# A layer's sums over keys in three single-pass matmuls instead of one in float32, and half of the next weights loaded a stage later

## The chip, the cores and the metric

The kernel runs on one Trainium2 chip, on all 8 of its cores. Each core has five engines that run their own instruction queues and meet by semaphores: TensorE (PE, matmuls; its weight loads are listed as PEld), VectorE (DVE), ScalarE (ACT), GpSimd (POOL) and SyncE (SP, which issues the DMAs). SBUF is the memory on the core, PSUM the eight banks that PE writes. The time is device microseconds of the slowest core; the cores don't talk to each other.

## The reference

Two transformer layers over 2048 tokens of 128 features, each an attention and a mixture of experts with a layer norm behind it. The change lies in the second layer's attention (16 heads of 64, causal) and touches the loading for the experts behind it (32 experts of 96 hidden units, 4 chosen, and a shared one of 256).

```python
def _L1_attn_ref(x, wq, wk, wv, wo):
    q, k, v = (proj(wq), proj(wk), proj(wv))          # [b, 16, s, 64]
    scores = jnp.einsum('bhqd,bhkd->bhqk', q, k) * scale
    scores = jnp.where(causal, scores, -jnp.inf)
    probs = jax.nn.softmax(scores, axis=-1)
    out = jnp.einsum('bhqk,bhkd->bhqd', probs, v)
    return jnp.einsum('bse,he->bsh', out, wo)         # after the heads are joined

def _L1_ffn_ref(...):
    ...
    act = jax.nn.silu(g) * u
    eo = jnp.einsum('tei,eih->teh', act, w_down)
    routed = jnp.einsum('te,teh->th', combine, eo)
    sh = jax.nn.silu(x @ sh_gate) * (x @ sh_up) @ sh_down
    sh = sh * jax.nn.sigmoid(x @ sh_gate_w)
    return (routed + sh).reshape(orig_shape)
...
x = _layernorm(x + _L1_attn_ref(...), axis=-1)
x = _layernorm(x + _L1_ffn_ref(...), axis=-1)
```

## The kernel before

Every core computes the first layer for all tokens, and of the second layer only its own 16 of each 128 tokens, 256 in all. Four stages follow each other, each a block in which the five engines have their own programs: `layer0_attention`, `layer0_experts`, `layer1_attention`, `layer1_experts`. A block begins when all engines are through the one before.

In `layer1_attention` the value matrix is not applied to the tokens first. The kernel sums the tokens themselves, weighted by the exponentials (x times probabilities, "sums over keys"), and multiplies by the value and output matrices at the end. The work goes by units: a unit is one tile of 128 keys against one chunk of 512 columns, which are two token tiles of 16 own tokens in 16 heads each (the last tile of a chunk has 256 columns). There are 72 units in 8 turns, turn m having 2(m+1) of them (the first two turns are swapped). For a unit u:

- PE computes the scores as a product of split parts. `product` (L797 to L801) makes three matmuls of hi x hi, hi x lo and lo x hi, where hi is a value rounded to the type fp32r, which PE takes in a single pass, and lo the rest. A fourth matmul (L1329) adds the shift by the row's maximum, and in the last two units of a turn a fifth (L1332) the mask. Three PSUM banks take turns for the scores.
- ACT takes the exponential into `probs`, one of 5 buffers (L1395).
- POOL adds `probs` to the turn's running total (L1262 the first, L1265 the others).
- PE adds the sums over keys of that unit into the turn's bank, in one float32 matmul (L1342), two units behind the scores (`SUMS_BEHIND1`).

Ahead of a turn its row maxima are needed. PE computes the scores once more by rows (L1305, L1307), DVE takes their maxima (L1427), up to two a unit, in two alternating banks, and then the peak and the shift (L1432, L1440). At the end of a turn, PE sums the total over the partitions (the denominator, L1350), DVE takes its reciprocal (L1447) and multiplies the turn's sums by it (the mix, L1451). `layer1_steps` writes the order of all these steps out by hand; PE and DVE walk through the same list, each taking the kinds of steps that it has, so the order of each queue is fixed.

The last stage's weights, 26 tiles of 128 x 512, are loaded by SP in two halves of 13 at the start of the attention (`Experts1Weights.sync`, L1171), and POOL rounds their owner columns to fp32r after unit 30 (L1177). In `layer1_experts` PE makes two float32 matmuls a tile for gate and up (L1548, L1549), ACT a silu and a copy (L1593, L1594) into four buffers, POOL their product (L1534), and DVE weighs it by the gates. The gates' own splitting stands in ACT's queue behind its tenth tile (L774), and PE does nothing past tile 9 before them.

## Time and profile before

| | |
|---|---|
| three timed runs | 791.12 us median (791.1 to 791.57) |
| the profiled execution, slowest core's span | 788.4 us (the eight cores 781.1 to 788.4) |
| what lies around that span, by the median | 2.7 us |
| PE busy | 708.2 us, 90% |
| DVE busy | 498.9 us, 63% |
| ACT busy | 451.3 us, 57% |
| POOL busy | 273.4 us, 35% |
| mean granted TensorE clock, core 2 | 0.939 of 2.4 GHz |

Times are in us from the start of the profiled core's span (core 2), unless marked ns. An engine's share over the whole span mixes stages with different limits, so the rows below are read by stretch. The profiled execution's own time isn't given apart from its span; the three timed runs are. The clock is given as the share of full speed that TensorE was granted: 1.00 is 2.4 GHz, 0.50 is 1.2 GHz.

### The profile page before, as it was taken

How to read it: one execution, taken by the hardware profiler on the slowest of the kernel's cores; microseconds unless marked ns; L12 is line 12 of the kernel's file. 1: busy time of each engine (PE TensorE's matmuls, PEld its weight loads, DVE VectorE, ACT ScalarE, POOL GpSimd, SP SyncE). 2: the span in 40 equal slices, each digit the busy share in tenths (PEclk: the TensorE clock that was granted, in tenths of full speed). 3: DMA queues.
4: the chain of work that ended last, by engine and by line, in shares of the span. 5: the costliest groups of instructions: out<-in, count | busy, mean ns of one | idle time of the engine just before them, and what ended most of it. 6: DMA issues, size and time to landing. Idle time of an engine off the chain costs nothing. (4 is left out here: it accounts for less than half of the span.)

```text
span 788.4 us, 10725 instructions; the slowest of 8 cores (781.1 to 788.4 us)
## 1 busy us (share of the span) xinstructions
PE 708.2 (90%) x3560; PEld 476.4 (60%) x3560; DVE 498.9 (63%) x1220; ACT 451.3 (57%) x870; POOL 273.4 (35%) x288
## 2 busy tenths in 40 slices
PE   5696999999999884999999999977899999999796
PEld 1564555656666544787778778755455455445585
DVE  5078667857899636778888888675556554221323
ACT  2643478568566664899999999763122222222552
POOL 5000223322334442224444344220144464554252
PEclk9868899999999996899999999976799999999899
DMA  4211000200200002300001000027000000000000
GB/s 92 54 21 34 0 1 1 55 2 2 54 2 1 2 2 77 91 4 26 31 30 32 31 30 1 1 84 264 1 0 1 0 1 0 1 0 1 1 0 8
DMA packets 11562, 20.50 MB, mean 26 GB/s; under 512 B 882, under 2 KB 6388, under 8 KB 10996
## 3 DMA queue, kind: packets, MB, share of 16 engines
q1 hardware_dynamic: 11508, 19.82, 9.1%
q8 instruction: 29, 0.48, 0.3%
q14 instruction: 25, 0.20, 0.1%
HBM read 15.49 MB, written 0.13 MB: 20 GB/s over the span
## 5 line engine op out<-in xcount | busy, mean ns | idle before, releaser
L599 DVE CUSTOM_DVE_ANT_0 ps<-ps,const 128x384 f32<-128x384 f32 (+1 forms) x256 | 133.5, 563 | 33.8 <-PE ps L450 32.9
L1005 DVE TENSOR_TENSOR f_hid_lo<-f_hid,f_hid_hi 128x512 fp32r<-128x512 f32 x128 | 128.4, 1036 | 32.8 <-ACT f_hid_hi L975 32.8
L559 ACT ACTIVATE a_probs<-ps 128x384 f32<-128x384 f32 (+1 forms) x256 | 109.3, 482 | 68.4 <-PE ps L468 67.4
L1395 ACT ACTIVATE a_probs<-ps 128x512 f32<-128x512 f32 x72 | 41.3, 573 | 142.1 <-PE ps L1329 110.3
L1265 POOL TENSOR_TENSOR a_total<-a_total,a_probs 128x512 f32<-128x512 f32 (+1 forms) x64 | 77.3, 1207 | 80.0 <-ACT a_probs L1395 79.8
L468 PE MATMUL ps<-a_q_st,a_k_own 128*128 128x384 f32 (+1 forms) x256 | 93.6, 387 | 5.0 <-DVE a_row_max L599 5.0
L450 PE MATMUL ps<-a_k_own,a_q_st 128*128 128x384 f32 (+1 forms) x256 | 89.8, 373 | 9.2 <-DMA a_k_own<-a_k_st 4.3
L970 ACT ACTIVATE f_hid<-ps,f_w 128x512 f32<-128x512 f32 x128 | 86.4, 675 | 5.2 <-PE ps L801 3.9
L390 POOL TENSOR_SCALAR_AFFINE_SELECT a_probs<-a_probs 128x512 f32<-128x512 f32 x60 | 39.6, 660 | 135.0 <-ACT a_probs L559 135.0
L881 POOL TENSOR_TENSOR f_yT<-f_yT,f_gated 128x512 f32<-128x512 f32 x32 | 43.2, 1351 | 123.7 <-DVE f_gated L1017 123.7
L975 ACT ACTIVATE f_hid_hi<-f_hid 128x512 fp32r<-128x512 f32 x128 | 81.0, 633 | 6.0
L1427 DVE TENSOR_REDUCE a_row_max<-ps 128x1 f32<-128x512 f32 (+3 forms) x80 | 47.6, 607 | 49.4 <-PE ps L1305 31.3
L1342 PE MATMUL ps<-a_probs,x 128*128 128x512 f32 (+1 forms) x144 | 74.1, 599 | 0.0
L468 PEld LDWEIGHTS ps<-a_q_st,a_k_own 128*128 128x128 f32 x256 | 47.9, 192 | 38.2 <-ACT a_probs L559 26.0
L450 PEld LDWEIGHTS ps<-a_k_own,a_q_st 128*128 128x128 f32 x256 | 49.8, 199 | 22.9 <-ACT a_vT L529 6.9
L394 POOL TENSOR_SCALAR_AFFINE_SELECT a_probs<-a_probs 128x512 f32<-128x512 f32 x60 | 38.7, 646 | 71.7 <-ACT a_probs L559 71.7
L484 PE MATMUL ps<-a_probs,a_v_pv 128*32 128x256 f32 (+2 forms) x704 | 53.6, 402 | 3.9 <-POOL a_probs L394 2.7
L799 PE MATMUL ps<-f_hid_hi,f_w_hi 128*128 128x512 f32 x128 | 51.0, 398 | 3.7 <-DVE f_hid_lo L1005 3.6
L1447 DVE RECIPROCAL a_rec<-ps 128x512 f32<-128x512 f32 x8 | 26.9, 3357 | 42.0 <-PE ps L1350 42.0
L799 PE MATMUL ps<-f_x_hi,f_w_hi 128*128 128x512 f32 x128 | 51.1, 399 | 1.3 <-ACTq L955 1.0
L800 PE MATMUL ps<-f_x_lo,f_w_hi 128*128 128x512 f32 x128 | 50.6, 395 | 0.0
L801 PE MATMUL ps<-f_x_hi,f_w_lo 128*128 128x512 f32 x128 | 50.6, 395 | 0.0
(219 smaller groups left out, 1391.1 us busy)
## 6 DMA issues: line engine op xcount, KB each, us to landing
f_w<-in_ffn SPq DMA_DIRECT2D x2, 3328.0 KB, 20.0
f_w<-in_ffn SPq DMA_DIRECT2D x8, 578.5 KB, 3.9
a_k_own<-a_k_st SPq DMA_DIRECT2D x16, 256.0 KB, 4.1
x<-in_x SPq DMA_DIRECT2D x4, 256.0 KB, 7.7
const<-in_const SPq DMA_DIRECT2D x1, 557.5 KB
a_wq<-in_wq SPq DMA_DIRECT2D x1, 512.0 KB, 9.5
a_wk<-in_wk SPq DMA_DIRECT2D x1, 512.0 KB, 10.6
a_wv<-in_wv SPq DMA_DIRECT2D x1, 512.0 KB, 10.4
```

The lines of the kernel that those rows point to most:

```text
L450: nc.tensor.matmul(bank[:, 0:(hi_t - lo + 1) * P], q_st[:, g % QB0, t * P:(t + 1) * P], k_own[:, b, a, lo * P:(hi_t + 1) * P], start=True, ...
L468: nc.tensor.matmul(ps[:, score_bank(u), (lo - kb + 1) * P:(hi_t - kb + 2) * P], k_own[:, b, a, kb * P:(kb + 1) * P], q_st[:, g % QB0, lo * ...
L484: last = nc.tensor.matmul(ps[quadrant(a), OUT_BANK + o % 2, u % TB * P:(v % TB + 1) * P], v_pv[:, b, kb, a, :], probs[:, (g * T + kb) % PB ...
L559: nc.scalar.activation(probs[:, (g * T + kb) % PB0, a, cols], ps[:, score_bank(u), cols], ACT.Exp, scale=SCALE0).then_inc(s_exp, 1)
L599: nc.vector.tensor_tensor_reduce(out=sc, in0=sc, in1=chip.const[:, CONST_MASK + (lo - t + 1) * P:CONST_MASK + (hi_t - t + 2) * P], scale=1 ...
L799: nc.tensor.matmul(out, w_hi, x_hi, start=start, stop=False, **kw)
L800: nc.tensor.matmul(out, w_hi, x_lo, start=False, stop=False, **kw)
L970: nc.scalar.activation(hid[:, k, f, :], ps[:, f, :], ACT.Gelu_apprx_tanh, bias=w[:, b, E0_B1 + f:E0_B1 + f + 1]).then_inc(s_hid, 1)
L975: nc.scalar.activation(hid_hi[:, k, f, :], hid[:, k, f, :], ACT.Copy).then_inc(s_hi, 1)
L1005: nc.vector.tensor_tensor(hid_lo[:, k, f, :], hid[:, k, f, :], hid_hi[:, k, f, :].bitcast(F32), ALU.subtract).then_inc(s_lo, 1)
L1265: nc.gpsimd.tensor_tensor(sums, sums, probs[:, u % NPB, lo:], ALU.add).then_inc(s_total, 1)
L1342: nc.tensor.matmul(ps[:, MIX_BANK + m % 2, lo:], chip.x[:, kt, :], probs[:, n % NPB, lo:], start=kt == 0, stop=n == last_unit(m), skip_gro ...
```

## The change

The probabilities are split as the scores' operands are. ACT takes each exponential twice from the same bank, once into `probs` in float32 and once into `p_hi` in fp32r, DVE subtracts one from the other into `p_lo`, and PE multiplies with `product` by the split tokens `row_hi` and `row_lo`, which POOL makes at the stage's start. DVE's new step "low" stands in the list behind the scores of the next unit. POOL's totals still come from `probs`. The new buffers take SBUF, so the second half of the last stage's weights now gets its tile, and its DMA, only in the last stage; POOL rounds its owner columns ahead of its fifth product there.

```diff
@@ layer1_steps
         steps.append(("scores", u))
+        if u:
+            steps.append(("low", u - 1))
...
+    steps.append(("low", len(UNITS1) - 1))
     steps += [("sums", u) for u in range(len(UNITS1) - SUMS_BEHIND1, len(UNITS1))]
@@ Experts1Weights
-        for n in range(self.LOADS):
-            sp.dma_start(self.units[:, self.load(n), :], io["ffn1"][self.load(n)].rearrange("f p c -> p f c")).then_inc(self.s_units[n], 16)
+        sp.dma_start(self.early[:, :, :], io["ffn1"][self.load(0)].rearrange("f p c -> p f c")).then_inc(self.s_units[0], 16)
+
+    def sync_late(self, sp):
+        sp.dma_start(self.late[:, :, :], self.chip.io["ffn1"][self.load(1)].rearrange("f p c -> p f c")).then_inc(self.s_units[1], 16)
...
+    def gpsimd_late(self, pool):
+
+        pool.wait_ge(self.s_units[1], 16)
+        self.chip.nc.gpsimd.tensor_copy(self.late_owner[:, :, :], self.late[:, :, E1_OWNER:E1_DOWN]).then_inc(self.s_owners, 1)
@@ layer1_attention, gpsimd
+                for c in range(NC):
+                    tiles = slice(c * TB, (c + 1) * TB)
+                    nc.gpsimd.tensor_copy(row_hi[:, tiles, :], chip.x[:, tiles, :]).then_inc(s_rhi, 1)
+                    pool.wait_ge(s_rhi, c + 1)
+                    nc.gpsimd.tensor_tensor(row_lo[:, tiles, :], chip.x[:, tiles, :], row_hi[:, tiles, :].bitcast(F32), ALU.subtract).then_inc(s_rlo, 1)
@@ layer1_attention, tensor
                         if n >= SCORE_BANKS:
-                            pe.wait_ge(s_exp, n + 1 - SCORE_BANKS)
+                            pe.wait_ge(s_phi, n + 1 - SCORE_BANKS)
...
-                        pe.wait_ge(s_exp, n + 1)
+                        pe.wait_ge(s_plo, n + 1)
+                        if kt % TB == 0:
+                            pe.wait_ge(s_rlo, kt // TB + 1)
...
-                        nc.tensor.matmul(ps[:, MIX_BANK + m % 2, lo:], chip.x[:, kt, :], probs[:, n % NPB, lo:], start=kt == 0,
-                                         stop=n == last_unit(m), skip_group_check=True).then_inc(s_pv, 1)
+                        product(nc, ps[:, MIX_BANK + m % 2, lo:], row_hi[:, kt, :], row_lo[:, kt, :], p_hi[:, n % NPB, lo:], p_lo[:, n % NPB, lo:],
+                                start=kt == 0, stop=n == last_unit(m), skip_group_check=True).then_inc(s_pv, 1)
@@ layer1_attention, scalar
                     nc.scalar.activation(probs[:, u % NPB, lo:], ps[:, SCORE_BANK + u % SCORE_BANKS, lo:], ACT.Exp, scale=SCALE1).then_inc(s_exp, 1)
+                    nc.scalar.activation(p_hi[:, u % NPB, lo:], ps[:, SCORE_BANK + u % SCORE_BANKS, lo:], ACT.Exp, scale=SCALE1).then_inc(s_phi, 1)
@@ layer1_attention, vector
+                    elif what == "low":
+                        lo, _ = columns(n)
+                        dve.wait_ge(s_phi, n + 1)
+                        nc.vector.tensor_tensor(p_lo[:, n % NPB, lo:], probs[:, n % NPB, lo:], p_hi[:, n % NPB, lo:].bitcast(F32), ALU.subtract).then_inc(s_plo, 1)
@@ layer1_experts
+            @block.sync
+            def _(sp):
+                weights.sync_late(sp)
+
             @block.gpsimd
             def _(pool):
                 gates.gpsimd(pool)
                 for f in range(FT1):
+                    if f == OWNERS_BEFORE:
+                        weights.gpsimd_late(pool)
                     pool.wait_ge(s_up_sb, f + 1)
...
-                        pe.wait_ge(weights.s_owners, weights.LOADS)
+                        pe.wait_ge(weights.s_owners, 1)
```

`OWNERS_BEFORE` is 4; the weigh step of tile 13 waits for the second owner cast.

PE's queue, in the late units of the attention, from one unit's shift matmul to the next one's. Before:

```order
L1329 MATMUL ps<-a_shift,a_ones_bf 128x512
L1342 MATMUL ps<-a_probs,x 128x512
L799 MATMUL ps<-a_qk_hi,a_x_hi 128x512
L800 MATMUL ps<-a_qk_lo,a_x_hi 128x512
L801 MATMUL ps<-a_qk_hi,a_x_lo 128x512
```

And after:

```order
L1357 MATMUL ps<-a_shift,a_ones_bf 128x512
L799 MATMUL ps<-a_p_hi,a_row_hi 128x512
L800 MATMUL ps<-a_p_lo,a_row_hi 128x512
L801 MATMUL ps<-a_p_hi,a_row_lo 128x512
L799 MATMUL ps<-a_qk_hi,a_x_hi 128x512
L800 MATMUL ps<-a_qk_lo,a_x_hi 128x512
L801 MATMUL ps<-a_qk_hi,a_x_lo 128x512
```

The one sum became three matmuls at the same place; nothing else moved on PE.

DVE's queue around the reciprocal of the fourth turn (unit 22), with maxima (`a_row_max`), peak (`a_neg_max`), shift, reciprocal (`a_rec`) and mix (`a_mixed`). Before:

```order
L1447 RECIPROCAL a_rec<-ps 128x512
L1451 TENSOR_TENSOR a_mixed<-ps,a_rec 128x512
L1427 TENSOR_REDUCE a_row_max<-ps 128x1 x3
L1432 TENSOR_REDUCE a_neg_max<-a_row_max 128x4
L1440 TENSOR_TENSOR a_shift<-ps,const 4x512
```

And after:

```order
L1477 TENSOR_TENSOR a_p_lo<-a_probs,a_p_hi 128x512
L1482 RECIPROCAL a_rec<-ps 128x512
L1486 TENSOR_TENSOR a_mixed<-ps,a_rec 128x512
L1477 TENSOR_TENSOR a_p_lo<-a_probs,a_p_hi 128x512
L1458 TENSOR_REDUCE a_row_max<-ps 128x1 x2
L1477 TENSOR_TENSOR a_p_lo<-a_probs,a_p_hi 128x512
L1458 TENSOR_REDUCE a_row_max<-ps 128x1
L1463 TENSOR_REDUCE a_neg_max<-a_row_max 128x4
L1477 TENSOR_TENSOR a_p_lo<-a_probs,a_p_hi 128x512
L1471 TENSOR_TENSOR a_shift<-ps,const 4x512
```

A subtraction stands between the maxima of every two units, and the first one behind a reciprocal stands behind the mix too.

POOL's queue in the last stage, from the gates' memset on. Before:

```order
L761 MEMSET f_gates 128x256
L1534 TENSOR_TENSOR f_prod<-f_up,f_silu 128x256 x26
L1528 UNCONDITIONAL_BRANCH
```

And after:

```order
L761 MEMSET f_gates 128x256
L1577 TENSOR_TENSOR f_prod<-f_up,f_silu 128x256 x4
L1197 CAST f_late_owner<-f_w_late 128x1664
L1577 TENSOR_TENSOR f_prod<-f_up,f_silu 128x256 x22
L1565 UNCONDITIONAL_BRANCH
```

The cast of the late half, with its wait for the DMA, stands ahead of POOL's fifth product of 26.

## Rows read from the trace of the kernel before

**Rows 1.** Windows: start and end, length; busy us by engine, PEclk, DMA share, GB/s.

```profile
539.10:561.40 22.30, 19.37 (x58) 10.45 (x58) 9.55 (x22) 2.81 (x6) 3.86 (x4) 0.62 0.39 142
561.40:630.40 69.00, 66.07 (x228) 34.34 (x227) 42.49 (x54) 14.63 (x26) 28.30 (x26) 0.98 0.00 1
630.40:724.30 93.90, 93.49 (x297) 46.26 (x298) 29.42 (x35) 24.44 (x42) 52.98 (x44) 1.00 0.00 1
```

**Rows 2.** Timeline, one late unit: start, us, engine, what, idle before and releaser.

```profile
702.11 1.13 PE L1342 MATMUL ps<-a_probs,x 128*128 128x512 f32 x2
702.21 0.60 ACT L1395 ACTIVATE a_probs<-ps 128x512 f32<-128x512 f32 x1 [1.47 <-PE ps L1329]
...
702.89 1.28 POOL L1265 TENSOR_TENSOR a_total<-a_total,a_probs 128x512 f32<-128x512 f32 x1 [0.79 <-ACT a_probs L1395]
...
703.30 0.39 PE L800 MATMUL ps<-a_qk_lo,a_x_hi 128*128 128x512 f32 x1
...
703.53 0.40 PE L801 MATMUL ps<-a_qk_hi,a_x_lo 128*128 128x512 f32 x1
...
704.17 0.70 PE L1342 MATMUL ps<-a_probs,x 128*128 128x512 f32 x1
```

**Rows 3.** Groups of DVE, 561.4 to 630.4: busy us, mean ns, idle before.

```profile
L1427 DVE TENSOR_REDUCE a_row_max<-ps 128x1 f32<-128x512 f32 (+3 forms) x39 | 24.1, 627 | 16.5 <-PE ps L1305 11.3 <-PE ps L1307 5.1
L1447 DVE RECIPROCAL a_rec<-ps 128x512 f32<-128x512 f32 x4 | 13.4, 3357 | 5.7 <-PE ps L1350 5.7
L1451 DVE TENSOR_TENSOR a_mixed<-ps,a_rec 128x512 f32<-128x512 f32 x4 | 2.8, 689 | 0.3
```

**Rows 4.** Timeline of the first layer's experts, POOL and DVE.

```profile
340.62 0.69 DVE L1005 TENSOR_TENSOR f_hid_lo<-f_hid,f_hid_hi 128x512 fp32r<-128x512 f32 x1 [0.55 <-ACT f_hid_hi L975]
...
358.63 1.29 POOL L881 TENSOR_TENSOR f_yT<-f_yT,f_gated 128x512 f32<-128x512 f32 x1 [4.21 <-DVE f_gated L1017]
...
358.92 1.55 DVE L1005 TENSOR_TENSOR f_hid_lo<-f_hid,f_hid_hi 128x512 fp32r<-128x512 f32 x1 [0.43 <-ACT f_hid_hi L975]
...
361.56 3.00 POOL L870 TENSOR_TENSOR f_w_lo<-f_w,f_w_hi 128x1152 fp32r<-128x1152 f32 x1
...
361.95 3.17 DVE L1005 TENSOR_TENSOR f_hid_lo<-f_hid,f_hid_hi 128x512 fp32r<-128x512 f32 x1
```

**Rows 5.** Timeline, an early reciprocal and the pause of PE behind it.

```profile
564.74 3.36 DVE L1447 RECIPROCAL a_rec<-ps 128x512 f32<-128x512 f32 x1 [1.14 <-PE ps L1350]
...
568.70 0.80 PE L1305 MATMUL ps<-a_x_hi,a_qk_hi 128*128 128x512 f32 x1 [2.02 <-DVE a_row_max L1427]
```

**Rows 6.** Windows behind that pause; PEclk is the third number from the end.

```profile
568.00:570.00 2.00, 1.30 (x2) 0.83 (x3) 2.00 (x5) 0.00 (x0) 0.00 (x0) 0.64 0.00 0
570.00:572.00 2.00, 2.00 (x5) 0.91 (x4) 0.50 (x2) 0.00 (x0) 0.00 (x0) 0.50 0.03 8
```

**Rows 7.** Timeline of the last stage, POOL, ACT and PE.

```profile
738.48 0.32 POOL L761 MEMSET f_gates<- 128x256 f32 x1 [14.63 <-POOLq L1459]
...
750.74 0.38 ACT L1593 ACTIVATE f_silu<-ps 128x256 f32<-128x256 f32 x1 [0.36 <-PE ps L1549]
...
753.11 0.70 PE L1548 MATMUL ps<-y,f_w 128*128 128x256 f32 x2 [1.32 <-DVE f_gateT L786]
...
755.01 0.73 POOL L1534 TENSOR_TENSOR f_prod<-f_up,f_silu 128x256 f32<-128x256 f32 x1 [1.95 <-ACT f_up L1594]
```

**Rows 8.** DMA issues: KB each, us to landing; and the two big loads apart.

```profile
f_w<-in_ffn SPq DMA_DIRECT2D x2, 3328.0 KB, 20.0
f_w<-in_ffn SPq DMA_DIRECT2D x8, 578.5 KB, 3.9
...
L1171 SPq DMA_DIRECT2D f_w<-in_ffn x2: 428/1465/2502, 524.1 to 524.6; - x2
...
DMA to landing us min/median/max: 15.7/20.0/24.4
```

**Rows 9.** Groups of POOL, 620 to 640: the owner casts.

```profile
L1177 POOL CAST f_owner<-f_w 128x1664 fp32r<-128x1664 f32 x2 | 3.1, 1576 | 0.0
```

More of the change, by code:

```diff
@@ L1158, in __init__, with rest, unit, owners @@
         self.router = sb("w_router", [P, N1 + 1])
-        self.units = sb("w", [P, FT1, E1_COLS])
-        self.owner = sb("owner", [P, FT1, P], F32R)
+        self.early, self.late = sb("w_early", [P, self.PER, E1_COLS]), None
+        self.owner = sb("owner", [P, self.PER, P], F32R)
+        self.late_owner = None
         self.s_router, self.s_owners = chip.sem("f1_load"), chip.sem("f1_owners")
         self.s_units = [chip.sem(f"f1_w{n}") for n in range(self.LOADS)]
+    def rest(self, ctx):
+        sb = lambda name, shape, dt=F32: ctx.enter_context(self.chip.nc.sbuf_tensor("f1_" + name, shape, dt))
+        self.late, self.late_owner = sb("w_late", [P, FT1 - self.PER, E1_COLS]), sb("late_owner", [P, FT1 - self.PER, P], F32R)
+    def unit(self, f, lo, hi):
+        return (self.early if f < self.PER else self.late)[:, f % self.PER, lo:hi]
+    def owners(self, f):
+        return (self.owner if f < self.PER else self.late_owner)[:, f % self.PER, :]
     def load(self, n):
@@ L1169, in sync @@
         sp.dma_start(self.router[:, :], io["router1"]).then_inc(self.s_router, 16)
-        for n in range(self.LOADS):
-            sp.dma_start(self.units[:, self.load(n), :], io["ffn1"][self.load(n)].rearrange("f p c -> p f c")).then_inc(self.s_units[n], 16)
+        sp.dma_start(self.early[:, :, :], io["ffn1"][self.load(0)].rearrange("f p c -> p f c")).then_inc(self.s_units[0], 16)
+    def sync_late(self, sp):
+        sp.dma_start(self.late[:, :, :], self.chip.io["ffn1"][self.load(1)].rearrange("f p c -> p f c")).then_inc(self.s_units[1], 16)
     def gpsimd(self, pool):
-        for n in range(self.LOADS):
-            pool.wait_ge(self.s_units[n], 16)
-            self.chip.nc.gpsimd.tensor_copy(self.owner[:, self.load(n), :], self.units[:, self.load(n), E1_OWNER:E1_DOWN]).then_inc(self.s_owners, 1)
+        pool.wait_ge(self.s_units[0], 16)
+        self.chip.nc.gpsimd.tensor_copy(self.owner[:, :, :], self.early[:, :, E1_OWNER:E1_DOWN]).then_inc(self.s_owners, 1)
+    def gpsimd_late(self, pool):
+        pool.wait_ge(self.s_units[1], 16)
+        self.chip.nc.gpsimd.tensor_copy(self.late_owner[:, :, :], self.late[:, :, E1_OWNER:E1_DOWN]).then_inc(self.s_owners, 1)
 def layer1_attention(chip, weights, later):
@@ L1202, in layer1_attention @@
         probs = sb("a1_probs", [P, NPB, BANK])
+        p_hi, p_lo = sb("a1_p_hi", [P, NPB, BANK], F32R), sb("a1_p_lo", [P, NPB, BANK], F32R)
+        row_hi, row_lo = sb("a1_row_hi", [P, T, E], F32R), sb("a1_row_lo", [P, T, E], F32R)
         total = sb("a1_total", [P, 2, BANK])
@@ L1514, in layer1_experts @@
         gates = Gates(chip, ctx, "f1", 6, TQ)
-        w = weights.units
+        weights.rest(ctx)
+        w = weights.unit
+        OWNERS_BEFORE = 4
         UPS, AHEAD_UP = 4, 10
@@ L1547, in first_products @@
                         pe.wait_ge(s_up_sb, f - 1)
-                    nc.tensor.matmul(ps[:, GATE_BANK + f % 2, 0:SQ], w[:, f, E1_GATE:E1_UP], chip.xT_own[:, :], start=True, stop=True)
-                    nc.tensor.matmul(ps[:, UP_BANK + f % 2, 0:SQ], w[:, f, E1_UP:E1_OWNER], chip.xT_own[:, :], start=True, stop=True).then_inc(s_up, 1)
+                    nc.tensor.matmul(ps[:, GATE_BANK + f % 2, 0:SQ], w(f, E1_GATE, E1_UP), chip.xT_own[:, :], start=True, stop=True)
+                    nc.tensor.matmul(ps[:, UP_BANK + f % 2, 0:SQ], w(f, E1_UP, E1_OWNER), chip.xT_own[:, :], start=True, stop=True).then_inc(s_up, 1)
                 def weigh(f):
@@ L1554, in weigh @@
                         pe.wait_ge(s_hid, f - 1)
-                    nc.tensor.matmul(ps[:, OWNER_BANK + f % 2, 0:SQ], weights.owner[:, f, :], gates.gT[:, :], start=True, stop=True).then_inc(s_owner, 1)
+                    if f == weights.PER:
+                        pe.wait_ge(weights.s_owners, 2)
+                    nc.tensor.matmul(ps[:, OWNER_BANK + f % 2, 0:SQ], weights.owners(f), gates.gT[:, :], start=True, stop=True).then_inc(s_owner, 1)
                 def down(f):
                     pe.wait_ge(s_hid, f + 1)
-                    nc.tensor.matmul(ps[:, SUM_BANK, 0:SQ], w[:, f, E1_DOWN:E1_COLS], hid[:, f % 3, :], start=False, stop=f == FT1 - 1,
+                    nc.tensor.matmul(ps[:, SUM_BANK, 0:SQ], w(f, E1_DOWN, E1_COLS), hid[:, f % 3, :], start=False, stop=f == FT1 - 1,
                                      skip_group_check=True).then_inc(s_down, 1)
```

1 line of the change is left out of this document (added).

## The prediction

> **What bounds the kernel now.** I read the busy shares by stretch first, then one period of the steady loop in the timeline, then the DVE groups. The second layer's attention runs from about 539 to 724 us. In its early stretch (units 4 to 29, where row maxima are still being made) PE is busy 66.07 of 69.00 us and DVE 42.49; in its late stretch (units 30 to 71) PE 93.49 of 93.90 and DVE 29.42 [rows 1]. PE is the bound there, and ACT and POOL follow it. One late period shows how: the float32 sum starts at 702.11, the next at 704.17, so a unit costs 2.06 us of PE; ACT's exp takes 0.60 and POOL's running total 1.28, after which POOL waits for the next exp [rows 2]. So a shorter PE stream would pay, if nothing else fills the 2.06 us.
>
> **PE.** The float32 sum and the first of the three split products behind it take 703.30 - 702.11 = 1.19 us, and a single-pass product starts 0.23 after the one before it (703.30 to 703.53) [rows 2]. So the float32 sum costs 0.96 and its three replacements 3 x 0.23 = 0.69: 0.27 saved for 512 columns, and I take 0.10 for 256. The early stretch has 22 wide and 4 narrow units, 6.3 us; the late one 39 and 3, 10.8 us. PE alone would need 62.7 and 83.1 us.
>
> **DVE and the hold.** Each unit adds a subtraction on DVE with both inputs in SBUF. The same kind (L1005) takes 0.69 us alone; so the early stretch gains 22 x 0.69 + 4 x 0.42 (an estimate by width) = 16.9 us of DVE work. Beside its 42.49 [rows 1] that is 59.4. DVE also waits for PE ahead of each reciprocal, 5.7 us over 4 of them [rows 3], of which I keep 5: 64.4 us, already more than PE's 62.7. And 0.69 is the price without company. When POOL had started its add at 358.63 for 1.29 us, L1005 at 358.92 took 1.55; behind POOL's 3.00 us from 361.56 it took 3.17. Both times it ends about 0.55 after POOL does [rows 4]. So the subtraction is held through POOL's whole instruction. In the changed loop POOL's total and ACT's second exp are released by the same first exp: the second exp is over 0.60 later, when POOL is halfway through its 1.28 [rows 2]. The subtraction is then ready inside the hold. It costs 0 to 1.55 - 0.69 = 0.86 more; I take half, 0.43, because a DVE that is behind comes sometimes to a free POOL. 26 x 0.43 = 11.2, so the early stretch is 75.6 us on DVE (64.4 to 86.8): +6.6 us (-4.6 to +17.8). There the bound moves from PE to DVE, as DVE's order has two row maxima, the subtraction and every reciprocal in one queue.
>
> The Trainium skill, SBUF — State Buffer, Who interferes with whom, states it as a rule: a VectorE instruction with two SBUF inputs contends with a GpSimd instruction that reads SBUF, and the second to issue waits for the first to finish. The two stretched rows agree with it; by it alone every subtraction that comes ready during a total is held to its end.
>
> **The reciprocals.** DVE is away 3.36 us for one, then 0.69 for the mix [rows 3, 5], and now the next subtraction and maximum stand behind both. Behind a denominator PE has its sums (0.69), a unit of 2.06 - 0.27 = 1.79 and the next scores (2.06 - 0.96 = 1.1 at most) before it needs them, some 3.6 us; DVE needs 0.2 + 3.36 + 0.69 + 0.69 = 4.9 for the subtraction alone, 5.6 with a maximum (0.63 on average [rows 3]), 6.4 with a hold. So PE stands still 1.3 to 2.8 us. Before, it stands in the same way once, 2.02 us at 568.70 [rows 5], and TensorE's granted clock then fell: 0.64 and 0.50 in the four us behind it, with PE busy 1.30 and 2.00 [rows 6]. That lost 0.36 x 1.30 + 0.50 x 2.00 = 1.5 us of its work. A late turn's reciprocal so costs 1.3 to 4.3; I take 2.5. In the early stretch the stalls are inside DVE's sum. The late stretch has three with units behind them: 83.1 + 7.5, and 0.7 (a narrow exp and a narrow subtraction, an estimate) for the last unit's second exp and subtraction, which now stand ahead of the last sums. 91.3 us, -2.6 (PE alone with three short stalls 88.0, -5.9; with three long ones and 1.5 us of waits for held subtractions 98.2, +4.3).
>
> **What hides.** ACT's second exp: 0.60 more in a period of 1.79, beside 0.60, and the score bank is needed three units later. The split of x (8 instructions) runs on POOL before the first exp. It can hold back DVE's own splits of the transposed x, 0 to 1.5 us; the first sums run in a stretch whose mean clock is 0.62 [rows 1] and save up to 1 us more for it. I set the two against each other: 0 (-1 to +1.5).
>
> **The last stage.** Half of the weights are now asked for when its block begins, 738.48 in this trace by POOL's memset [rows 7]. Before, both halves were in flight together: issued at 524.1 and 524.6, landed 15.7 and 24.4 later, so all 6656 KB by 549.0, 24.9 us after the first issue; 578.5 KB took 3.9 [rows 8]. The rate between them is (6656 - 578.5) / (24.9 - 3.9) = 289 KB per us, and 3328 KB take 3.9 + 2749.5 / 289 = 13.4 us (at least 11.5, from the 9.2 between the two landings with 2.3 ahead of it; at most 15.7). They land at 751.9. PE needs them only for unit 13, but POOL waits for them ahead of its fifth product: cast 1.58 us [rows 9], product 0.73, 0.07 of handing over, so ACT, which has four buffers, can start the ninth silu at 754.3 instead of 750.74 [rows 7]. That is 3.5 us late (1.6 to 5.8), and the gates, which ACT splits after its tenth unit, are as late. PE's pause there grows from 1.32 us [rows 7] to 4.8, longer than the 2.02 that brought the clock down above: 1.5 us more, or 0 if it doesn't fall. Together +5.0 (+1.6 to +7.3). Without the load and cast in attention POOL saves 1.58 us once, beside other work.
>
> The Trainium skill, TensorE: Matmul & The Clock Gate, HAM oscillation, says of thin matmuls that pauses between bursts throttle PE again, so that each burst starts slow. The fall behind the 2.02 us pause agrees with it; the 1.5 us is this trace's.
>
> **Sum.** 0 + 6.6 - 2.6 + 5.0 = +9.0 us. It is made against the profiled span of 788.4 us, slowest of eight cores; the timed runs have a median of 791.12, 2.7 more, which I take to stay. 791.1 + 9.0 = 800.1.
>
> **Rivals.**
> A, faster: DVE keeps up. The subtraction slips between POOL's totals, early stretch 64.4 (-4.6), late 88.0 (-5.9), lead -1, last stage still +5.0: 784.6. For it: DVE is busy only 42.49 of 69.00 and 29.42 of 93.90 now. Against it: the order puts the subtraction where POOL is in the middle of a total, and 64.4 leaves nothing for that. It decides below 0.1 us of hold per unit. 18%.
> B, no change: a hold of 0.22 per unit (early +1.0), late stretch -4, last stage +3: 791.1. 10%.
> C, much slower: every subtraction waits the whole hold (+17.8), every late reciprocal costs its long stall (+4.3), lead +1.5, load at its upper bound (+7.3): 822. This is what the rule of the SBUF page gives if DVE and POOL fall into step. For it: both are released by one exp in each period. Against it: DVE's lag changes with the number of maxima in a step, so they need not stay in step. 15%.
> D: the change doesn't do what it says, the new products taking two passes each like the float32 one. Against it: the same helper's products already show as one record each, 0.23 apart [rows 2]. It would add some 0.6 x 68 = 40 us. Under 1%, counted with C.
>
> **How the numbers follow.** The forecast has 57%. Its own range is 792 to 810. Eight in ten need part of A and of C: 785 to 815. A measurement of this kernel tells about 0.2% (1.6 us) from no change. Faster by more: A and a little of B, 20%; within it: most of B, 6%; slower: the rest, 74%.
>
> **What would show it.** The PE step: the new products 0.23 apart and a late period that can reach 1.8. The hold: the subtraction's median well above 0.69, near 1.1, with a maximum near 1.5, and its end about 0.55 behind POOL's. The moved bound: DVE busy 90% or more of the early stretch, with PE waiting for the row maxima and the subtraction, and that stretch 6 us longer. The reciprocals: PE pauses of 1.4 to 3 us behind each, and clock digits under 9 there. The last stage: POOL idle until some 13 us after the block's start, then the cast, with PE's pause near 5 us. A median of the subtraction at 0.7, or an early stretch under 66 us, would make A right; a late load that lands before 11 us would take most of the last term away.

## The result, and the profile after

The changed kernel takes 794.4 us (median), the kernel before 791.5 on the same chip: a ratio of 1.003, 95% interval 1.0019 to 1.0042. It is slower, as forecast, but by 2.9 us (2.4 by the ratio, 1.5 to 3.3), where the forecast had 9.0; the time lies inside the forecast's own range of 792 to 810. One of the changed kernel's seven runs took 842 us, with the cores of one die at a lower clock, and is not in the ratio. The page of the changed kernel, of its slowest core (span, busy shares, the granted clock in 40 slices, the two halves of the weights with KB and us to landing):

```profile
span 793.5 us, 11036 instructions; the slowest of 8 cores (784.1 to 793.5 us)
...
PE 704.3 (89%) x3632; PEld 493.8 (62%) x3632; DVE 568.1 (72%) x1292; ACT 485.0 (61%) x942; POOL 282.5 (36%) x296
...
PEclk9857999999999995899999999995798999999899
...
f_w_early<-in_ffn SPq DMA_DIRECT2D x1, 3328.0 KB, 15.6
f_w_late<-in_ffn SPq DMA_DIRECT2D x1, 3328.0 KB, 11.6
```

That core had a disturbance of its own (below), so I read stages as the median of the eight cores: the lead (from POOL's memset of the row maxima, where the attention's block starts, to the first exp) went from 22.0 to 22.4 us, the first exp to the start of the last stage (POOL's memset of the gates) from 192.3 to 189.1, the last stage from 49.9 to 53.6. The attention became faster and the last stage gave it back. The windows of the early and the late stretch on core 0 of the changed kernel, which answer to [rows 1] (busy us of PE, PEld, DVE, ACT and POOL, then the granted clock):

```profile
559.90:628.70 68.80, 62.47 (x254) 38.62 (x253) 59.51 (x80) 26.53 (x52) 29.43 (x26) 0.98 0.00 1
628.70:719.40 90.70, 86.83 (x338) 53.06 (x339) 75.84 (x77) 44.37 (x84) 52.84 (x43) 1.00 0.00 1
```

On the same core the kernel before has 69.0 and 93.8 us for these stretches (558.1 to 627.1 and 627.1 to 720.9), with PE busy 66.07 and 93.39. So PE works 3.6 and 6.6 us less, but only the late stretch became shorter, by 3.1: PE, idle 2.9 and 0.4 us before, is now idle 6.3 and 3.9, nearly all of it in pauses behind the reciprocals: 2.09, 0.86, 0.63, 1.37 and 1.37 us in the early stretch and 1.08, 1.17 and 1.20 in the late one, where before the early ones were 2.02, 0.46 and 0.45 and there was none over 0.25 in the late stretch.

Where this idle time lies is seen best unit by unit. A unit's exp (L1425, before L1395) starts once PE has its scores, so the distance from one exp to the next is the unit's length. There are 71 distances, each taken as the median of eight cores; the one called unit 7 ends at the exp of unit 7, counted from 0. From before to after, 53 of them become shorter by 0.13 to 0.19, mean 0.160, together 8.5 us. Seven become longer: 11 and 12, 17, 25, 35 and 47 by 0.74 to 0.78 each, 61 by 1.11, together 5.6 us. These are units behind reciprocals, 11 and 12 behind the same one; only unit 7, behind the first, stays at 6.2. The other eleven become shorter by 0.8 in all. The sum is -3.7 us (176.6 to 172.9).

```
distance from exp to exp, us, median of the eight cores
                 unit 7   8     11    12    17    25    47    61    66  | 53 ordinary, 18 others, all 71
before            6.22  2.23   2.41  2.33  2.83  2.95  2.61  2.07  2.07 |  124.5  52.1  176.6
after             6.17  2.16   3.16  3.07  3.61  3.70  3.37  3.18  1.91 |  116.1  56.9  172.9
owners12          6.16  2.15   3.16  3.07  3.61  3.70  3.37  3.19  1.92 |  116.1  56.6  172.7
no_low            6.20  2.16   2.56  2.18  2.99  3.11  2.77  1.91  1.92 |  116.0  51.7  167.7
no_hold           6.20  2.15   3.16  2.51  3.61  3.71  3.37  3.20  1.91 |  116.0  56.2  172.3
behind3           3.99  2.49   3.51  2.93  3.93  4.05  3.70  1.91  1.92 |                172.9
sum_f32           6.24  2.24   3.01  3.37  3.43  3.55  3.21  3.06  2.07 |  124.5  57.2  181.7
rec_copy          2.49  2.14   2.24  2.18  2.15  2.27  2.13  1.91  1.91 |  116.1  44.7  160.8
split             3.05  3.03   2.50  3.73  2.75  2.86  2.53  1.91  1.91 |  118.5  49.8  168.3
split3p           2.52  2.15   4.57  2.18  2.16  2.27  2.13  1.91  1.91 |  119.2  47.1  166.3
split_before      3.15  2.24   2.40  2.34  2.32  2.43  2.31  2.07  2.07 |  124.5  47.5  172.0
split3_before     2.66  2.23   3.25  2.34  2.32  2.43  2.31  2.07  2.06 |  124.5  47.9  172.4
```

An ordinary late unit in the timeline of the changed kernel, which answers to [rows 2]:

```profile
706.14 1.28 POOL L1293 TENSOR_TENSOR a_total<-a_total,a_probs 128x512 f32<-128x512 f32 x1 [1.59 <-ACT a_probs L1425]
...
706.58 1.38 DVE L1477 TENSOR_TENSOR a_p_lo<-a_probs,a_p_hi 128x512 fp32r<-128x512 f32 x1 [0.89 <-ACT a_p_hi L1426]
706.62 0.40 PE L801 MATMUL ps<-a_qk_hi,a_x_lo 128*128 128x512 f32 x1
706.95 0.39 PE L1357 MATMUL ps<-a_shift,a_ones_bf 4*128 4x512 bf16 x1
707.26 0.50 PE L799 MATMUL ps<-a_p_hi,a_row_hi 128*128 128x512 f32 x1
...
707.60 0.40 PE L800 MATMUL ps<-a_p_lo,a_row_hi 128*128 128x512 f32 x1
707.83 0.40 PE L801 MATMUL ps<-a_p_hi,a_row_lo 128*128 128x512 f32 x1
...
708.07 0.40 PE L799 MATMUL ps<-a_qk_hi,a_x_hi 128*128 128x512 f32 x1
```

The three products take 708.07 - 707.26 = 0.81 us of PE, not 0.69: the first lasts 0.34 to the second's start, the others 0.23 and 0.24. The subtraction (1.38) is held by the total (1.28) just as the prediction said, but DVE had waited 0.89 for it and nothing on PE waits behind it.

A turn, unit 25 of core 0, in the timeline of the changed kernel:

```profile
610.09 3.36 DVE L1482 RECIPROCAL a_rec<-ps 128x512 f32<-128x512 f32 x1 [0.70 <-PE ps L1380]
...
613.55 0.69 DVE L1486 TENSOR_TENSOR a_mixed<-ps,a_rec 128x512 f32<-128x512 f32 x1
...
614.16 0.68 DVE L1477 TENSOR_TENSOR a_p_lo<-a_probs,a_p_hi 128x512 fp32r<-128x512 f32 x1
...
614.76 1.28 DVE L1458 TENSOR_REDUCE a_row_max<-ps 128x1 f32<-128x512 f32 x2
...
615.50 0.50 PE L1333 MATMUL ps<-a_x_hi,a_qk_hi 128*128 128x512 f32 x1 [1.37 <-DVE a_row_max L1458]
```

PE stands still 1.37 us, because it needs a bank whose row maximum stands in DVE's queue behind the reciprocal, the mix and, now, the subtraction. In the kernel before, the maxima come right behind the mix, and the same pause of PE is 0.45 us (core 0):

```profile
611.56 0.69 DVE L1451 TENSOR_TENSOR a_mixed<-ps,a_rec 128x512 f32<-128x512 f32 x1
612.17 2.04 DVE L1427 TENSOR_REDUCE a_row_max<-ps 128x1 f32<-128x512 f32 x3
612.90 0.50 PE L1305 MATMUL ps<-a_x_hi,a_qk_hi 128*128 128x512 f32 x1 [0.45 <-DVE a_row_max L1427]
```

 Note the subtraction in the changed kernel: 0.68 us, unheld. The late turns at units 35 and 47 wait for a row maximum in the same way, and at unit 61, where no maximum is left to make, PE waits 1.20 us for the subtraction itself (same core and view):

```profile
639.29 0.50 PE L1333 MATMUL ps<-a_x_hi,a_qk_hi 128*128 128x512 f32 x1 [1.08 <-DVE a_row_max L1458]
...
666.58 0.50 PE L1333 MATMUL ps<-a_x_hi,a_qk_hi 128*128 128x512 f32 x1 [1.17 <-DVE a_row_max L1458]
...
696.85 0.50 PE L799 MATMUL ps<-a_p_hi,a_row_hi 128*128 128x512 f32 x1 [1.20 <-DVE a_p_lo L1477]
```

The last stage of the slowest core, rows that answer to [rows 7]:

```profile
740.48 0.32 POOL L761 MEMSET f_gates<- 128x256 f32 x1 [14.49 <-POOLq L1494]
...
752.07 1.57 POOL L1197 CAST f_late_owner<-f_w_late 128x1664 fp32r<-128x1664 f32 x1 [2.45 <-DMA f_w_late<-in_ffn]
...
753.60 4.13 POOL L1577 TENSOR_TENSOR f_prod<-f_up,f_silu 128x256 f32<-128x256 f32 x6
...
754.41 0.38 ACT L1638 ACTIVATE f_silu<-ps 128x256 f32<-128x256 f32 x1 [1.84 <-POOL f_prod L1577]
...
755.63 0.39 ACT L774 ACTIVATE f_gate_hi<-ps 128x256 fp32r<-128x256 f32 x1
...
756.60 1.22 PE L1591 MATMUL ps<-y,f_w_early 128*128 128x256 f32 x2 [2.62 <-DVE f_gateT L786]
```

POOL waits 2.45 us for the load and casts for 1.57; its products, ACT's silu and the gates come later in a chain, and PE's pause for the gates is 2.62 us, 1.32 before. This core had the shortest landing of the eight (11.6 us); over the cores the pause is 2.62 to 5.25, in the median 3.6.

### The profile page after: what moved, and what is told of

Same layout as the page of the kernel before. It is cut to its first block and busy times, and to the rows that moved or that the text cites. A ratio compares the mean times of both kernels' runs of the same rounds, so it can differ in the third digit from the quotient of the medians.

```text
span 793.5 us, 11036 instructions; the slowest of 8 cores (784.1 to 793.5 us)
## 1 busy us (share of the span) xinstructions
PE 704.3 (89%) x3632; PEld 493.8 (62%) x3632; DVE 568.1 (72%) x1292; ACT 485.0 (61%) x942; POOL 282.5 (36%) x296
## 5 line engine op out<-in xcount | busy, mean ns | idle before, releaser
L1425 ACT ACTIVATE a_probs<-ps 128x512 f32<-128x512 f32 x72 | 41.4, 574 | 113.1 <-PE ps L1357 88.7
L1293 POOL TENSOR_TENSOR a_total<-a_total,a_probs 128x512 f32<-128x512 f32 (+1 forms) x64 | 78.9, 1232 | 82.7 <-ACT a_probs L1425 82.5
L1477 DVE TENSOR_TENSOR a_p_lo<-a_probs,a_p_hi 128x512 fp32r<-128x512 f32 x72 | 71.8, 1000 | 10.5 <-ACT a_p_hi L1426 10.3
L800 PE MATMUL ps<-f_hid_lo,f_w_hi 128*128 128x512 f32 x128 | 50.1, 392 | 0.0
## 6 DMA issues: line engine op xcount, KB each, us to landing
f_w_late<-in_ffn SPq DMA_DIRECT2D x1, 3328.0 KB, 11.6
```

The lines of the kernel that those rows point to most:

```text
L800: nc.tensor.matmul(out, w_hi, x_lo, start=False, stop=False, **kw)
L1293: nc.gpsimd.tensor_tensor(sums, sums, probs[:, u % NPB, lo:], ALU.add).then_inc(s_total, 1)
L1477: nc.vector.tensor_tensor(p_lo[:, n % NPB, lo:], probs[:, n % NPB, lo:], p_hi[:, n % NPB, lo:].bitcast(F32), ALU.subtract).then_inc(s_plo, 1)
```

## The experiments

All were timed in five rounds beside the kernel before. Ratios are to that kernel, with their 95% intervals; the kernel before measured 790.3 to 791.3 us in these rounds.

### Is it the late load? no_late, late_alone, owners12

`no_late` undoes the second part of the change:

```diff
-        return (self.early if f < self.PER else self.late)[:, f % self.PER, lo:hi]
+        return self.early[:, f % self.PER, lo:hi]
...
-                weights.sync_late(sp)
-                        weights.gpsimd_late(pool)
```

> The changed kernel without the late half of the weights: tiles 13 to 25 of the last stage compute with the first half's weights, so there is no late DMA, no late cast and no wait for either. Theory 1 (POOL waits for the late DMA ahead of its fifth product, and ACT, the gates and PE wait behind it): the last stage is as long as before, about 3.1 us shorter than in the changed kernel, 791.3 us. Rival (the wait is hidden and the attention alone makes the kernel slower): 794.4, as the changed kernel.

Measured 788.2 us, ratio 0.9981 (0.9963 to 0.9999); the last stage is back at 49.6, the attention at 189.0. Without the late half, then, the sums over keys cost nothing; they gain 1.5 us (0.1 to 2.9 by the interval, so just clear of nothing). `late_alone` is the other half: the kernel before with the new weights class and the last stage of the changed kernel.

```diff
-        self.units = sb("w", [P, FT1, E1_COLS])
+        self.early, self.late = sb("w_early", [P, self.PER, E1_COLS]), None
...
+    def sync_late(self, sp):
+        sp.dma_start(self.late[:, :, :], self.chip.io["ffn1"][self.load(1)].rearrange("f p c -> p f c")).then_inc(self.s_units[1], 16)
```

> The kernel before with only the second part of the change: half of the weights loaded in the last stage, with the cast ahead of POOL's fifth product; the attention is untouched. Theory 1: +3 us, 794.5. Rival: 791.5, as before.

Measured 796.7, ratio 1.0081 (1.0056 to 1.0105): +6, twice what I expected, and the attention unchanged at 192.3. The last stage takes 57.6 (median of the cores) where it takes 53.6 in the changed kernel. The difference is the landing. The late load lands 11.8 to 16.4 us after its issue here, on six of eight cores after 14.8 or more; in the changed kernel after 11.6 to 14.0. In `late_alone` seven of the eight cores begin the stage within 1.3 us of each other (each by its own start), in the changed kernel they are spread over 10. In `owners12` below seven of eight begin within 1.8 us and its loads land after 11.9 to 15.5. That cores which load together slow each other is what these rows suggest; no run varied it by itself. Core 0 of `late_alone`, two windows (the clock is the third number from the end) and then rows of its timeline:

```profile
754.00:758.00 4.00, 0.78 (x2) 0.69 (x3) 0.48 (x1) 1.59 (x5) 4.00 (x7) 0.71 0.00 0
758.00:762.00 4.00, 4.00 (x12) 3.27 (x11) 0.85 (x2) 1.32 (x4) 1.09 (x3) 0.50 0.00 0
```

```profile
752.69 1.57 POOL L1194 CAST f_late_owner<-f_w_late 128x1664 fp32r<-128x1664 f32 x1 [6.17 <-DMA f_w_late<-in_ffn]
...
757.22 1.22 PE L1573 MATMUL ps<-y,f_w_early 128*128 128x256 f32 x2 [6.34 <-DVE f_gateT L786]
```

After the pause of 6.34 us the granted clock is 0.50, the lower of its two levels. `owners12` keeps the late load and moves only the cast that waits for it behind twelve products:

```diff
-OWNERS_BEFORE = 4
+OWNERS_BEFORE = 12
```

> The changed kernel with the late owner cast ahead of POOL's 13th product instead of its fifth; nothing is left out. Theory 1: the load lands some 12 us after the block's start, long before the 13th product, so nobody waits; only the cast's 1.6 us stand in POOL's queue, which has idle time there: 791.3 to 791.8. Rival (the load's traffic, not the wait, slows the stage): 794.4.

Measured 789.1, ratio 0.9995 (0.9973 to 1.0016): not told from the kernel before, and 2 us under the theory. The late loads are no faster (11.9 to 15.5 us), but the last stage takes 49.7 again and PE's pause is 1.32 again. POOL's timeline:

```profile
743.29 1.59 POOL L1577 TENSOR_TENSOR f_prod<-f_up,f_silu 128x256 f32<-128x256 f32 x2 [0.29 <-ACT f_up L1639]
...
748.49 1.57 POOL L1197 CAST f_late_owner<-f_w_late 128x1664 fp32r<-128x1664 f32 x1
```

So what costs is not the load but the cast's place in POOL's queue. The kernels below start from `owners12`, except `no_low` (from the changed kernel) and the last two (from the kernel before).

### What does the subtraction cost? no_low, no_hold, sum_f32

```diff
-            steps.append(("low", u - 1))
...
-                        pe.wait_ge(s_plo, n + 1)
+                        pe.wait_ge(s_phi, n + 1)
-                        product(..., p_hi[:, n % NPB, lo:], p_lo[:, n % NPB, lo:],
+                        product(..., p_hi[:, n % NPB, lo:], p_hi[:, n % NPB, lo:],
```

> The changed kernel without DVE's subtraction: the three products use the rounded part twice, so the sums are wrong in their low part, and PE's, ACT's and POOL's work is the same. Theory 1 (DVE's subtractions, with those that POOL holds, cost PE its pauses): PE alone sets the attention, 71 units x 0.16 us = 11 us under the kernel before, and with the last stage's 3.1 that is 783.5. Rival (the pauses come from the reciprocals and the second exp, the subtractions are hidden): 793 to 794.

Measured 787.5, ratio 0.9960 (0.9945 to 0.9974), between the two theories (783.5, and 793 to 794). The attention falls from 189.1 to 183.0, and the table says where: the ordinary units stay at 116.0, the turns lose 5.2. At unit 17 it is 3.61 to 2.99, which is 0.62 for a subtraction of 0.68. The other 0.9 lies behind the last exp, where the last sums wait for the last subtraction: from there to the end of the block it is 16.1 us in the changed kernel and 15.3 here. So the subtraction costs time in the turns and at the end, and nowhere else. The last stage of this kernel still has the late cast, 53.8.

`no_hold` takes away what holds the subtraction:

```diff
-nc.gpsimd.tensor_tensor(sums, sums, probs[:, u % NPB, lo:], ALU.add)
+nc.gpsimd.memset(sums, 1.0)
```

> owners12 with GpSimd's addition to the total (L1293, 1.28 us, reads two arrays) replaced by a fill with ones, which reads nothing; so the denominators are wrong. It takes away what makes VectorE's subtraction take up to 1.39 us instead of 0.68. Theory: where VectorE sets the pace it finds GpSimd idle, and where it is held it has time, so nothing changes: 789 +- 1, the subtractions of the late stretch at 0.68 in place of 1.2 on average. Rival (the step of the prediction that charged half the hold of each subtraction in the early stretch, 22 of them at 0.3 to 0.6 us): 7 to 13 us less, 776 to 782.

Measured 786.9, ratio 0.9963 (0.9946 to 0.9979), 2.2 us less than `owners12`, whose interval overlaps this one, and far from the 7 to 13. The groups of DVE in the attention of core 0 in this kernel:

```profile
L1477 DVE TENSOR_TENSOR a_p_lo<-a_probs,a_p_hi 128x512 fp32r<-128x512 f32 x61 | 42.5, 699 | 20.1 <-ACT a_p_hi L1426 20.1
```

and in the changed kernel:

```profile
L1477 DVE TENSOR_TENSOR a_p_lo<-a_probs,a_p_hi 128x512 fp32r<-128x512 f32 x61 | 64.5, 1059 | 10.4 <-ACT a_p_hi L1426 10.3
```

Without the hold DVE works 22 us less and waits 9.8 longer for the high part, and against `owners12` the sum over the 71 units falls by 0.4: unit 12 is 0.56 shorter (3.07 to 2.51), an early unit 0.1 longer. Behind the last exp 0.6 more is saved (16.1 to 15.5), as the last sums wait for a subtraction that is held. That is 1.0 us of attention. The hold is real, and nearly all of it is paid in DVE's spare time. (The profiles don't show the rest of the 2.2 us.)

`sum_f32` keeps all of DVE's and ACT's new work and gives PE the float32 sum again:

```diff
-                        product(nc, ps[:, MIX_BANK + m % 2, lo:], row_hi[:, kt, :], row_lo[:, kt, :], p_hi[:, n % NPB, lo:], p_lo[:, n % NPB, lo:],
+                        nc.tensor.matmul(ps[:, MIX_BANK + m % 2, lo:], chip.x[:, kt, :], probs[:, n % NPB, lo:], start=kt == 0,
```

> owners12 with the sums over keys as one float32 product again; the low and high parts of the weights are still made, and the sum still waits for the low part. Complete in its result. It separates TensorE's gain from VectorE's cost. Theory: each of the ordinary units (about 60 of 71, where the interval from one exp to the next fell by 0.15 to 0.16 us) is set by TensorE alone, so they go back to the intervals of before, while the turns of the blocks keep the longer interval: 60 times 0.155, 9.3 us above owners12's 789.1, so 798. Rival: the ordinary units are set by the chain exp, high part, low part, sum; then they stay where they are and the time is 789 to 791.

Measured 797.0, ratio 1.0080 (1.0064 to 1.0096), as the theory had it: the ordinary units are back at exactly 124.5, the turns stay long (57.2). This splits the change in attention cleanly: PE gains 8 to 9 us over 71 units, and the new work in DVE's queue costs 5 in the turns. ACT's second exp, which this kernel has too, costs the ordinary units nothing.

### What does a reciprocal cost? rec_copy, behind3

```diff
-nc.vector.reciprocal(rec[:, n % 2, :], ps[:, DEN_BANK, :])
+nc.vector.tensor_copy(rec[:, n % 2, :], ps[:, DEN_BANK, :])
```

> The changed kernel with the late owners' cast moved to the last of the twelve places (as in owners12), and VectorE's reciprocal of the denominators (8 instructions, 3.36 us each) replaced by a plain copy of them; so the attention's outputs are not divided rightly. Theory: the change made each reciprocal cost TensorE some 0.9 us at the turns of the blocks (unit intervals 0.75 to 1.1 longer than before), and the last reciprocal stands on the path as before: 7 times 0.9 and 3.36 - 0.7 once, together 9.0 us off owners12's 789.1, so 780. Rival, the prediction's price of 2.5 us a turn: 7 times 2.5 and 2.7, 20 us, so 769. Second rival, the turns are covered and only the last reciprocal counts: 786.4.

Measured 774.8, ratio 0.9813 (0.9790 to 0.9835): 14.3 us off `owners12`, more than the 9 and less than the 20. The units give 11.9 of it. The last reciprocal, which the expectation counted at 2.7, gives only 0.4 (from the last exp to the end of the block 16.1 to 15.7): it runs beside the output products of an earlier turn, and PE waits 0.36 us for its mix. The rest of the 14.3 the profiles don't show. I had the turns of the late stretch about right and had overlooked the first: unit 7 is 6.2 us long in both kernels and 2.49 here. So a block of 3.36 us in DVE's queue had cost the kernel before too; the change only made it dearer.

```diff
-SUMS_BEHIND1 = 2
+SUMS_BEHIND1 = 3
```

> owners12 with the sums asked for three units after their scores, not two. Complete kernel. Theory A: TensorE's pauses behind a reciprocal are waits for the low part of the weights; one unit more (1.9 us) covers them, 7 turns by 0.9 us off: 783. Theory B: the pause is a wait for a row maximum that stands in VectorE's queue behind the same reciprocal (one at 645.89 was), which this does not move: 789 +- 1.

Measured 789.2, ratio 0.9991 (0.9976 to 1.0005): theory B by the time, but the table shows a part of A in its place. Unit 61, where PE waits for the low part, falls from 3.19 to 1.91, and unit 62 then rises from 1.91 to 2.66, where PE still waits 0.69 for it: about half of that pause is covered. At 17, 25 and 47, where PE waits for a row maximum, 0.32 to 0.35 is lost. Unit 7 falls by 2.2 and unit 4 rises by 1.6, for which no cause was looked for, and the total is the same.

### Shorter blocks: split, split3p, and the same without the change

`split` cuts each reciprocal in two and lets the next unit's subtraction and maxima pass between:

```diff
             steps.append(("low", u - 1))
+            if rest is not None:
+                steps.append(("rest", rest))
+                rest = None
...
-                        nc.vector.reciprocal(rec[:, n % 2, :], ps[:, DEN_BANK, :]).then_inc(s_rec, 1)
+                        nc.vector.reciprocal(rec[:, n % 2, 0:BANK // 2], ps[:, DEN_BANK, 0:BANK // 2])
+                    elif what == "rest":
+                        nc.vector.reciprocal(rec[:, n % 2, BANK // 2:], ps[:, DEN_BANK, BANK // 2:]).then_inc(s_rec, 1)
```

> owners12 with each reciprocal cut into two halves of 256 columns, the next unit's subtraction standing between them in VectorE's queue. Complete kernel. Theory: what waits behind the reciprocal is late by the length of one block of VectorE's work; with halves of 1.7 us the pause at a turn falls from 0.9 to under 0.4 us, 3 to 4 us off in 7 turns: 786. Rival: VectorE's total is the same and the row maxima behind both halves are as late as before: 789, or 790 with the fixed cost of 8 instructions more.

Measured 784.1, ratio 0.9931 (0.9907 to 0.9954), 2 us better than the theory: 2.2 of the 4.3 us in the units come from units 7 and 8 together. `split3p` does it in three pieces, one unit apart:

```diff
-                        nc.vector.reciprocal(rec[:, n % 2, 0:BANK // 2], ps[:, DEN_BANK, 0:BANK // 2])
+                        nc.vector.reciprocal(rec[:, n % 2, 0:BANK // PIECES], ps[:, DEN_BANK, 0:BANK // PIECES])
+PIECES = 3
```

> owners12 with each reciprocal in three pieces (171 columns or so), one unit apart, in place of two halves. Complete kernel. Theory: what stands behind a piece waits for its length, 1.1 us where the half took 1.7; in the turns split still lies 7.5 us above the kernel whose reciprocals are copies, of which the halves took 4.4 of 11.9: a third piece takes 1.5 to 2.5 more, 782. Rival: at the turns VectorE's total work, not the length of a piece, is what TensorE waits for: 784, or 785 with eight more fixed costs.

Measured 782.3, ratio 0.9892 (0.9874 to 0.9910). It is the fastest complete kernel here, and the theory's 782. Unit 25 of its core 0, which answers to the turn shown above:

```profile
603.98 1.22 DVE L1490 RECIPROCAL a_rec<-ps 128x171 f32<-128x171 f32 x1
...
605.11 1.22 DVE L1462 TENSOR_REDUCE a_row_max<-ps 128x1 f32<-128x512 f32 x2
...
606.25 0.68 DVE L1481 TENSOR_TENSOR a_p_lo<-a_probs,a_p_hi 128x512 fp32r<-128x512 f32 x1
606.26 0.50 PE L1337 MATMUL ps<-a_x_hi,a_qk_hi 128*128 128x512 f32 x1
...
606.85 1.22 DVE L1490 RECIPROCAL a_rec<-ps 128x171 f32<-128x171 f32 x1
```

A maximum now stands behind 1.2 us of reciprocal, not 3.36, and PE's row of L1337 has no wait. The early turns still cost: unit 11 is 4.57 and 9 is 3.87 (3.16 and 2.75 in `owners12`). PE there waits 1.62 us for the last piece of a reciprocal and 0.64 for the mix behind one (core 0): what needs the whole reciprocal gets it later.

The same cut in the kernel before:

> The kernel before, with each reciprocal cut into two halves of 256 columns, half a unit's work apart (8 instructions more). Complete kernel. Theory: the gain of the halves (owners12 789.1, split 784.1) is partly there without the change: the pause at unit 7 (an interval of 6.2 us in both kernels) shrinks by 2.3 as it did in split; the other turns of the kernel before are 0.3 to 0.5 long, not 0.9 to 1.3, and give 0.1 to 0.3 each: 3 us off, 787.5. Rival A: the whole gain belongs to the subtraction behind the reciprocal, so nothing but unit 7: 788.2. Rival B: it gains as much as in split, 5 us: 785.5.

```diff
         steps.append(("scores", u))
+        if rest:
+            steps.append(rest.pop(0))
...
+            rest = [("rest%d" % k, turn - 1) for k in range(1, PIECES)]
```

Measured 785.4, ratio 0.9941 (0.9924 to 0.9957): 5.6 us off. The units give 4.6 of it, 3.07 in unit 7 alone and 0.2 to 0.5 at 17, 25, 35 and 47. Rival B was the nearest by the time. And with three pieces:

> The kernel before, with each reciprocal in three pieces, one unit apart, as in split3p. Complete kernel. It tells what the change itself is worth when no long reciprocal stands in the turns. Theory: without the subtractions VectorE has less work at the turns, so the halves had taken nearly all of their pauses (the sum of the intervals from exp to exp fell from 176.6 to 172.0; with reciprocals that cost nothing it would be about 60 times 0.16 above rec_copy's 160.8, 170.4); the third piece takes 0.3 to 1 more: 785. The changed kernel in the same form (split3p, 782.3) then stands 2.5 to 3 ahead, where the change with whole reciprocals was 1 to 2 ahead. Rival: the third piece gives here what it gave in split3p against split, 2: 783.4.

Measured 785.8, ratio 0.9932 (0.9915 to 0.9949): no gain over two, since without the subtractions the halves had already taken the pauses. Taken together: most of what `split` wins has nothing to do with the sums over keys. With whole reciprocals the sums alone are worth 0.2% (`no_late`), with pieces of three 0.4% (0.9892 against 0.9932, the two intervals just apart).

## Why the prediction came out at three times the change

Most of the miss, 6.8 us, lies in the early stretch, where a step of the reasoning failed. In the late stretch two wrong sizes cancel: too much gain on PE and too high a price for the reciprocals.

**PE, mis-sized.** Predicted 0.27 us a wide unit, measured 0.15 to 0.16. The three products cost 0.81, not 0.69. The float32 sum's 0.96 was measured from the shift's bf16 matmul ahead of it; that distance holds about 0.11 us which any first product behind it pays (0.34 against 0.23). Behind an fp32r matmul, without the transition, a float32 sum takes 0.86 (the one at 600.13 on core 0 of the kernel before). The prediction subtracted bare distances from one with the transition in it, and so counted the transition as saved. Over 61 wide units that is about 7 us too much gain.

**The early stretch, the step that failed.** Predicted +6.6, measured -0.2. The step was to add up DVE's busy time, its waits and half a hold for each subtraction, to find 75.6 us against PE's 62.7, and to call DVE the bound of the whole stretch. DVE's busy time came as it was forecast without a hold, 59.5 us against 59.4 (70.6 with it), and that is 86% of the stretch, not the 90% or more named as the sign of a moved bound. The length of 68.8 us is neither engine's sum: it is PE's work of 62.5 and its pauses of 6.3 behind the reciprocals. DVE is the pace only there. In the ordinary units it has time for a subtraction of 0.7 or of 1.4 us; in a turn, where it has none, it is late, and so mostly finds POOL idle and pays 0.68. The stretch's median subtraction is 682 ns, with a maximum of 1395 (core 0), and 5 of its 26 took over 0.9 us; the late stretch, with DVE idle, has 1382 in the median (core 2). The size of a hold was right (0 to 0.86 us). The charge of 11.2 us for it was not: taking the hold away altogether was worth 0.4 us in all 71 units (`no_hold`). Rival A had the small hold right, but not the time: its 64.4 us is still DVE's sum, and the stretch took 68.8 although the median subtraction was the 0.7 that was to make A right. And where A let the subtraction slip between the totals, it slipped behind them.

The Trainium skill, SBUF — State Buffer, Who interferes with whom, has the contention itself as a rule, and the rows agree (1.38 beside a total, 0.70 when POOL only fills). `no_hold` shows that 22 us of it on DVE can be worth 0.4 in the units.

**The reciprocals.** Predicted 2.5 us each for three late turns, from PE pauses of 1.3 to 2.8 and a fall of the clock. The pauses are there, but shorter than the shortest forecast: 1.08, 1.17 and 1.20 us (core 0). As a cost against before, a late turn is 0.75 to 1.1 us, and behind it the clock stayed at its upper level (mean 1.00 in the window of the late stretch). In the early turns a part of the pause was there before (0.45 of 1.37 at unit 25). The mechanism was right, the price was two to three times too high. The late stretch came out at -3.1 against -2.6 because this error and PE's lay on opposite sides, which is luck. (With three short stalls the prediction's own terms add up to 87.7 us, not its 88.0.)

**The last stage.** Predicted +5.0, measured +3.7 (53.6 against 49.9, medians of the cores). The chain is the one described, link by link: landing (13.4 forecast; 11.6 to 14.0), cast, fifth product, ninth silu, gates. The landing was shorter than forecast on seven cores of eight, and PE's pause 3.6 us in the median, not 4.8 (2.62 to 5.25).

**The lead.** Predicted 0 (-1 to +1.5), measured +0.4; which of its two parts moved was not looked into.

**The sum.** By the medians of the cores, 0.4 - 3.2 + 3.7 = +0.9 us; timed, +2.9. Medians of stages need not add up to the whole, and means do: by the means of the eight cores it is +0.3 ahead of the attention, +0.6 in the lead, -1.9 from the first exp, +4.1 in the last stage, together +3.1 (784.7 to 787.7). So the two profiles hold the timed difference; the medians leave out the cores that fared worse than the others. Most of this is core 2, the slowest, in the attention, and cores 0, 4 and 7 in the last stage (54.6 to 55.6). On core 2 PE stands still 2.09 us behind the reciprocal at 563.58, as core 0 does behind its own, but where core 0 is back at a clock of 1.00 from 572 on, core 2 stays at the lower level until about 579. Windows of core 2:

```profile
566.00:568.00 2.00, 0.46 (x2) 0.42 (x3) 2.00 (x4) 0.57 (x2) 0.61 (x1) 1.00 0.00 0
568.00:570.00 2.00, 2.00 (x9) 1.30 (x7) 2.00 (x5) 0.00 (x0) 0.00 (x0) 0.71 0.03 8
570.00:572.00 2.00, 2.00 (x7) 1.06 (x6) 0.89 (x3) 0.95 (x2) 0.28 (x1) 0.50 0.00 0
572.00:574.00 2.00, 2.00 (x7) 1.20 (x6) 1.49 (x3) 0.13 (x1) 1.00 (x1) 0.50 0.00 0
574.00:576.00 2.00, 2.00 (x5) 0.80 (x4) 0.26 (x1) 1.08 (x2) 0.43 (x1) 0.50 0.00 0
576.00:578.00 2.00, 2.00 (x6) 1.19 (x5) 1.10 (x1) 0.00 (x0) 0.83 (x1) 0.50 0.00 0
578.00:580.00 2.00, 2.00 (x7) 1.07 (x6) 2.00 (x1) 0.32 (x1) 0.00 (x0) 0.73 0.00 0
```

And of core 0:

```profile
568.00:570.00 2.00, 2.00 (x8) 0.87 (x6) 2.00 (x5) 0.00 (x0) 0.00 (x0) 0.63 0.03 8
570.00:572.00 2.00, 2.00 (x7) 1.30 (x7) 0.89 (x2) 1.09 (x2) 0.90 (x1) 0.52 0.00 0
572.00:580.00 8.00, 7.14 (x28) 4.12 (x28) 6.83 (x8) 3.26 (x6) 3.87 (x4) 1.00 0.00 0
```

From the first exp on, the attention of core 2 takes 195.9 us where the others take 188.7 to 190.0. The granted clock is 1.00 in the window of the pause and 0.50 in those behind it, though PE is then busy throughout. Why the fall is long on one core and short on another stays open, and one profile of each kernel doesn't tell how often it is long.

## What to carry to other kernels

Before you call an engine the bound of a stretch, look at how its load is spread: DVE's busy sum, but for the hold, was forecast to 0.1 us and the conclusion was wrong, since the load was late only behind a few long instructions. A contention that needs both engines at once cost next to nothing here, because the engine that was late mostly arrived after the other was done. And look for the longest instruction in the queue that everything passes through: cutting the reciprocal into pieces was worth more (0.6%) than the whole change with its better-placed cast, which isn't told from nothing, and moving one cast behind work that doesn't need it took back what the late load had cost.
